# Moving column copies, stores and waits in a graph, attention and expert kernel

### Which function is being tuned?

```python
xn = layernorm(x)
# graph part: for both directions of the edges
m1 = segment_sum(relu((xn @ W1_1 + b1_1)[rows] + (xn @ W2_1 + b2_1)[cols]), rows)
m2 = segment_sum(relu((xn @ W1_2 + b1_2)[cols] + (xn @ W2_2 + b2_2)[rows]), cols)
gnn = relu(xn @ Wr + br + concat(m1, m2) @ Wo + bo)
# mix part: linear attention, 4 heads of 64
kv  = einsum('bhsd,bhse->bhde', layernorm(k), layernorm(v)) / S
mix = (q @ kv) @ wo.T + bo
x = x + gnn + mix
# experts: 8, top 1, capacity 977
h = layernorm(x); e = argmax(softmax(h @ gate_w + gate_b))
x = x + gate * (relu(h @ w1[e] + b1[e]) @ w2[e] + b2[e])
```

### Which lines change?

Six edits. The projection transposes into two banks in turn. ACT converts the source list before it issues its third `halves` store and the `dst` stores. In the edge stage ACT copies own columns for block i + 2 in chunk 3 (it was i + 1 in chunk 0), evicts the previous window in chunk 1 (was 0) and the new window in chunk 2 (was 1). PE computes the own rows in chunk 2 (was 1), and its spreads wait for each half of the previous addition. In the node stage ACT, not SyncE, issues the four stores of a tile.

```diff
-        p_T, p_g = p_one, p_col[:, 0:4, :]
+        p_T, p_g = (p_one, p_col[:, 4, :]), p_col[:, 0:4, :]
...
+            act.wait_ge(s_cols, 1)
+            nc.scalar.copy(ix.src[:, :], cols[:, RG * 128:RG * 128 + NT]).then_inc(s_src, 1)
             act.dma_start(hv[0:2 * RG * 128, :].rearrange("(g r h) n -> r g (h n)", r=128, h=2)[:, :, 128:256],
                           tiles[:, :, 0:128]).then_inc(s_recd, 16)
             for h in range(2):
                 act.dma_start(tabs.dst.rearrange("(g r h e) -> r g h e", r=128, h=2, e=64)[:, :, h, :],
                               recs[:, :, h, 1, :]).then_inc(s_rowd, 16)
-            act.wait_ge(s_cols, 1)
-            nc.scalar.copy(ix.src[:, :], cols[:, RG * 128:RG * 128 + NT]).then_inc(s_src, 1)
...
-                    if t >= 1:
-                        pe.wait_ge(s_xT, t)
+                    if t >= 2:
+                        pe.wait_ge(s_xT, t - 1)
...
                 relu(i, c)
-                if c == 0 and past(i, 1):
+                if c == 1 and past(i, 1):
                     evict(i - 1, 1 - b, j - 1 + b)
-                if c == 0 and more:
-                    take(i + 1)
-                if c == 1 and more:
+                if c == 2 and more:
                     high(i + 1, 1 - b)
+                if c == 3 and (not isinstance(i, int) or i + 2 <= LASTW):
+                    take(i + 2)
...
-                if c or past(i, 1):
-                    pe.wait_ge(s_add, 2 * q)
                 for u in range(NS):
                     strip = slice(u * W, (u + 1) * W)
+                    if u % 2 == 0 and (c or past(i, 1)):
+                        pe.wait_ge(s_add, 2 * q - 1 + u // 2)
...
-                    if c == 1:
+                    if c == 2:
                         own_rows(i + 1, 1 - b)
...
-                t = s - 4
-                if live(t):
-                    sp.wait_ge(s_ln, 4 * t + 4)
-                    for r in SPLIT:
-                        sp.dma_start(rows_n[r, bass.ds(t, 1), :], xr[r, c:c + 1, :, :].rearrange("p o k d -> p o (k d)")
-                                     ).then_inc(s_st[c], 16)
-                        sp.dma_start(rows_o[r, bass.ds(t, 1), :], xr[r, c:c + 1, 1, :]).then_inc(s_st[c], 16)
...
+                    act.wait_ge(s_ln, 4 * t + 4)
+                    for r in SPLIT:
+                        act.dma_start(rows_n[r, bass.ds(t, 1), :], xr[r, d:d + 1, :, :].rearrange("p o k d -> p o (k d)")
+                                      ).then_inc(s_st[d], 16)
+                        act.dma_start(rows_o[r, bass.ds(t, 1), :], xr[r, d:d + 1, 1, :]).then_inc(s_st[d], 16)
```

More of the change, by code:

```diff
@@ L351, in _ @@
                     act.wait_ge(s_T, t + 1)
-                    nc.scalar.copy(xT[:, :, t * P:(t + 1) * P], p_T[:, 0:2 * P].rearrange("p (k n) -> p k n", k=2)
+                    nc.scalar.copy(xT[:, :, t * P:(t + 1) * P], p_T[t % 2][:, 0:2 * P].rearrange("p (k n) -> p k n", k=2)
                                    ).then_inc(s_xT, 1)
@@ L515, in _ @@
                     pe.wait_ge(s_norm, t + 1)
-                    if t >= 1:
-                        pe.wait_ge(s_xT, t)
+                    if t >= 2:
+                        pe.wait_ge(s_xT, t - 1)
                     for k in range(2):
-                        last = nc.tensor.transpose(p_T[:, k * P:(k + 1) * P], xn[0:P, t % 2, k * 128:(k + 1) * 128],
+                        last = nc.tensor.transpose(p_T[t % 2][:, k * P:(k + 1) * P], xn[0:P, t % 2, k * 128:(k + 1) * 128],
                                                    ident[0:P, 0:P])
@@ L1059, in _ @@
             high(0, 0)
+            take(1)
             windows(act, step, gather_kv, fold, use_kv)
@@ L1430, in step @@
                     ex.load(sp, s - 4, s - 4)
-                t = s - 4
-                if live(t):
-                    sp.wait_ge(s_ln, 4 * t + 4)
-                    for r in SPLIT:
-                        sp.dma_start(rows_n[r, bass.ds(t, 1), :], xr[r, c:c + 1, :, :].rearrange("p o k d -> p o (k d)")
-                                     ).then_inc(s_st[c], 16)
-                        sp.dma_start(rows_o[r, bass.ds(t, 1), :], xr[r, c:c + 1, 1, :]).then_inc(s_st[c], 16)
             sp.dma_start(ex.b1r[:, :], a["L0_ffn_b1"].rearrange("e (f p) -> (e f) p", p=128)).then_inc(ex.s_b1, 16)
-            pipeline(sp, step, TT, 0, TT + 3, 4, 4)
-            for c in range(4):
-                sp.wait_ge(s_st[c], 64 * ((TT - c + 3) // 4))
+            pipeline(sp, step, TT, 0, TT - 1, 4, 4)
         @block.gpsimd
@@ L1504, in _, with step @@
         def _(act):
-            def step(s, b):
+            def step(s, c):
+                b, d = c % 2, (c - 1) % 4
                 t = s - 1
@@ L1526, in step @@
                                    ).then_inc(s_xTc, 1)
+                    act.wait_ge(s_ln, 4 * t + 4)
[3 more added lines that the diff above has]
+                        act.dma_start(rows_o[r, bass.ds(t, 1), :], xr[r, d:d + 1, 1, :]).then_inc(s_st[d], 16)
             act.wait_ge(s_const, 2)
-            pipeline(act, step, TT, -1, TT, 1)
+            pipeline(act, step, TT, -1, TT, 1, 4)
+            for c in range(4):
+                act.wait_ge(s_st[c], 64 * ((TT - c + 3) // 4))
         @block.tensor
```

### Where does the old version spend its time?

The page is one execution under the profiler, slowest core; times in us unless marked ns, Lnnn a source line. Parts: engine busy times, 40 slices in busy tenths (PEclk is TensorE's granted clock), DMA queues, the critical chain, the costliest instruction groups (busy, mean ns, idle before and its releaser), DMA issues. The chain is left out here.

```text
span 3092.0 us, 50568 instructions
## 1 busy us (share of the span) xinstructions
PE 2264.2 (73%) x12526; PEld 914.7 (30%) x12526; DVE 2019.1 (65%) x4007; ACT 1323.5 (43%) x2127; POOL 1800.5 (58%) x1921
## 2 busy tenths in 40 slices
PE   2867766677777777666766766777766774999997
PEld 1322211112222222211111111111115563676675
DVE  5778888877787777777777777667654555223222
ACT  1225555555545555445444445555542220333333
POOL 2637777677677777677777777777762332223222
PEclk7989999989889999989989989999988996999999
DMA  7468888777778888788888888888866552123320
GB/s 181 149 190 256 248 254 248 233 239 239 235 237 253 256 254 256 236 249 248 250 248 245 251 248 252 252 263 262 261 202 204 172 179 68 56 64 106 85 56 1
DMA packets 268922, 632.83 MB, mean 205 GB/s; under 512 B 70293, under 2 KB 126102, under 8 KB 268853
## 3 DMA queue, kind: packets, MB, share of 16 engines
q0 software_dynamic: 139360, 500.09, 53.6%
q1 hardware_dynamic: 110881, 126.74, 13.1%
q10 hardware_dynamic: 18612, 5.18, 0.8%
HBM read 559.65 MB, written 78.18 MB: 206 GB/s over the span
## 5 line engine op out<-in xcount | busy, mean ns | idle before, releaser
L746 POOL DMA_INDIRECT gb<-gtab,gidx x1616 | 1532.1, 948 | 621.8 <-issue 457.6
L992 ACT ACTIVATE gb<-gb 128x1024 f32<-128x1024 f32 x808 | 846.5, 1055 | 827.4 <-DVE gb L821 770.9
L821 DVE TENSOR_TENSOR gb<-gb,p_bc 128x1024 f32<-128x1024 f32 x808 | 949.5, 1216 | 349.5 <-PE p_bc L1076 228.8
L1076 PE MATMUL p_bc<-win,hotT 32*128 32x512 f32 x3232 | 475.2, 658 | 358.3 <-DVE gb L821 355.0
L1100 PE MATMUL p_win<-gb,edge_hot 128*32 128x512 f32 x3232 | 477.4, 665 | 3.1 <-ACT gb L992 3.1
L1087 PE MATMUL p_win<-ww,own 128*32 128x512 f32 x1616 | 268.5, 797 | 218.1 <-ACT own L1011 218.1
L1076 PEld LDWEIGHTS p_bc<-win,hotT 32*128 32x128 f32 x3232 | 130.4, 189 | 692.6 <-DVE gb L821 561.5
L830 DVE SCALAR_TENSOR_TENSOR equal<-gb,p_op 128x512 bf16<-128x512 int16 x404 | 274.1, 678 | 0.0
L1808 POOL DMA_INDIRECT out<-y,slot_out x64 | 65.9, 1030 | 342.1 <-DVE y L1895 325.9
L1938 PE MATMUL p_y<-w,hT 128*128 128x256 f32 x1024 | 222.4, 379 | 0.7 <-ACT hT L1826 0.7
L1926 PE MATMUL p_hid<-tokT,w 128*128 128x512 f32 (+1 forms) x512 | 211.1, 573 | 0.9 <-DVE tokT L1864 0.9
(11 more groups left out here) (263 smaller groups left out, 2212.9 us busy)
## 6 DMA issues: line engine op xcount, KB each, us to landing
gb<-gtab,gidx POOLq DMA_INDIRECT x1616
msum<-wres SPq DMA_DIRECT2D x388, 64.0 KB
w<-in_L_ffn_w SPq DMA_DIRECT2D x16, 1024.0 KB, 6.4
rows<-relrows SPq DMA_DIRECT2D x404, 32.0 KB
gtab<-gs SPq DMA_DIRECT2D x50, 224.0 KB
nparts<-msum SPq DMA_DIRECT2D x50, 224.0 KB
ntab<-xr SPq DMA_DIRECT2D x50, 224.0 KB
hktab<-hkst SPq DMA_DIRECT2D x50, 112.0 KB
```

Of the source, the lines that this page charges most:

```text
L746: pool.indirect_dma_start(gb[:, c, s, :], None, tabs.gather, bass.IndirectOffsetOnAxis(gidx[:, b, s, c:c + 1], 0)).then_inc(s_g[c], 16)
L821: V.tensor_tensor(gb[:, c, u, 0:2 * D], gb[:, c, u, 0:2 * D], p_bc[:, u, :], ALU.add).then_inc(s_add, 1)
L992: S.activation(gb[:, c, u, 0:2 * D], gb[:, c, u, 0:2 * D], ACT.Relu).then_inc(s_relu, 1)
L1076: last = T.matmul(p_bc[:, u, :], hotT[strip, b, c * 128:(c + 1) * 128], win[strip, b, :], start=True, stop=True)
```

### What were the times without the change?

| what | before |
| --- | --- |
| time, median of 3 | 3,094.05 us |
| profiled execution: its time / its span | 3,093.71 us / 3,092.0 us |
| busy PE / DVE / ACT / GpSimd | 2,264.2 / 2,019.1 / 1,323.5 / 1,800.5 us |
| gathers (L746): count, mean of one | 1616, 948 ns |
| additions (L821), relu (L992): mean of one | 1,216 ns, 1,055 ns |
| PE at 250:700 / 700:1300 / 1300:1900 / 1900:2350 us: granted clock | 0.96 / 0.91 / 0.90 / 0.87 |
| node stage, ACT per tile: the copies L1518 and L1525, the root L1511 | 0.58, 0.37, 0.29 us |
| node stage, SyncE per tile | 4 loads, 4 stores, 0.53 us apart |

### What did the forecast say?

The prediction took GpSimd's gathers to bound the edge blocks, about 2,090 us of the span. It subtracted 65 us (edge loop), 12 (node stage) and 7 (start) from 3,094, giving 3,010 us, between 2,970 and 3,062.

### Did it help?

New time over old: 0.9694, so faster.

The kernel after took 3,000.03 us (median of 4, from 2,996.07 to 3,004.39), the kernel before 3,093.84 us on the same chip: ratio 0.9694, 95% interval 0.9677 to 0.9711, 94 us less. The profiled execution took 2,999.8 us, its span is 2,998.0 us.

A forecast was written before the change was run, and what follows sets the result against it.

The forecast's parts named there:

- GpSimd as the bound: Edge blocks: GpSimd paces them; 1616 gathers at 1.25 us each, 404 chunks of four needing 2,020 us.
- The edge loop's term: Edge loop: columns copied two blocks ahead and spreads waiting for each half of the addition save 65 us together.
- The ceiling: Edge loop: beyond 2,020 us of gathers, the 109.5 us of waits for a buffer are all it can give.
- the discount for the clock: Edge loop: part of the 109.5 us stays, as PE at times runs at the lower clock level.
- The node stage's term: Node stage: SyncE's issues pace a tile at 4.34 us; ACT's chain makes it about 4.0, saving 12 us over 50 tiles.
- The start's term: Start: DVE's wait for the list conversion shrinks, but stores still precede ACT's first square root; 7 us saved.
- The second transposed bank: Projection: transposing into two banks in turn gives nothing, since PE streams already.
- The strongest way to a slower kernel: Node tiles take 5.5 us, later evictions hold PE, the loop gains nothing: about 3,145 us; slower given 0.05.

### Why was the prediction right, and where its reasons were off?

**Main cause of the outcome.** The kernel went from 3,094 to 3,000 us, and 64 of the 94 us came from the edge loop. There GpSimd paces, with 1616 gathers of 0.95 us and 0.30 us of issue each, and the loop's loss was the time by which a gather started later than that, mostly for want of its buffer: 76 us before, 11 after. The buffer was late because PE stood 204 us, 2.1 us in each block, waiting for ACT's copies of the own columns, right in front of the sums that free the buffer. Shown by runs: with the copies moved two blocks ahead and nothing else the kernel took 3,030.5 us against 3,104.8 (ratio 0.9759), the wait for columns was gone from each block, the edge stage was 68 us shorter and the loss 6 us; with the copies left one block ahead, and evictions and products one chunk later, so that the copies stood ahead of the eviction, it took 3,047.9 us (0.9818), and that wait was gone too.

**GpSimd as the bound: right.** The prediction gave the gathers a floor of 1616 x 1.25 = 2,020 us, and it held: from the first gather to the end of the last one passed 2,103 us before, 2,039 after, and 2,035 with the copies alone. Another 26 us lie between the last gather and the end of the stage, before and after. The idle time for issue stayed at 458 us over the whole kernel. The Trainium skill, "DMA: Bandwidth & Descriptors", section "SWDGE vs HWDGE vs iDMA", says that software on GpSimd computes the descriptors of the DMAs that GpSimd issues. The trace agrees as far as it goes: every gather holds the engine for 0.95 us, in each kernel.

**The edge loop's term, 65 us: measured 64, but its size was partly luck, and one of its two mechanisms did next to nothing.** The prediction named the late columns and the waits for each half of the addition side by side and did not price them apart. With the half waits alone the kernel took 3,093.3 us against 3,098.7, a ratio of 0.9986 whose interval reaches 1.0001, though PE's wait for additions fell from 343 to 84 us. With copies, evictions and own-row products moved and no half waits it took 3,034.5 us (0.9802), while that same wait rose from 343 to 410 us. Most of it was slack. The own-row wait was the smaller number and the costly one, because of what stands behind it in PE's order.

**The ceiling and what stays below it: the step that was wrong.** The prediction added the 109.5 us that the profile puts down to buffers to the 2,020 us, took them as all that the loop could give, and expected some 45 us to stay, for stretches in which TensorE runs at the lower of its two clock levels. But the 2,020 us hold 0.30 us of issue for every gather, and so do the 156 waits inside the 109.5 us: 47 us were counted twice. What could be gained was 76 us, 62 of them in waits for buffers and the rest in gaps that the profile puts down to issue. The whole change gained 65 of these, nearly all, so the discount for the clock stood in for the double count. The clock does not explain a remainder either: the run with the copies alone had the lower granted clock, 0.91, 0.89 and 0.85 over 250:700, 700:1300 and 1300:1900 us, against 0.94, 0.93 and 0.90 with evictions and products moved too, and the smaller loss, 6 against 14 us. In both, the largest gaps, 4.3 and 6.7 us, stand where the loop's attention piece changes over in the middle of the stage. DVE's wait for landing gathers rose from 108 us before to 130 after and 217 with the copies alone, and the mean of a gather stayed at 0.95 us.

**The node stage's term, 12 us: right mechanism, too small.** The prediction had SyncE's eight issues as the old pace (4.34 us a tile) and ACT's chain as the new one, about 4.0 us. The chain is what the trace shows, but it is shorter: the 50 tiles follow each other every 3.80 us on average (4.23 before). In one tile of 3.74 us, four issues lie 0.50 us apart, not 0.53, and 1.67 us pass from the root to the first store. The stage fell by 20.6 us, 0.41 us a tile and not 0.25; with the stores on ACT alone the same stage fell by 20.1 us and the kernel's ratio was 0.9947. The Trainium skill, "DMA: Bandwidth & Descriptors", section "Issuing engines are not separate DMA queues", says that starting DMAs from several engines saves only the time a sequencer needs to start them. The trace agrees: the same transfers, and the gain is the four issues that left SyncE's order.

**The start's term, 7 us: right mechanism, somewhat small.** It measured 11.2 us to the first gather, of which the list conversion alone gave 9.9 (that kernel's ratio was 0.9969). The limit was as forecast, ACT's stores ahead of its first square root. But the conversion did not push them back: the store behind it started 3.1 us later and took 5.71 us to issue where it had taken 8.80, so it ended at the same time, and the first root came at 51.2 us, 10.2 us earlier.

**The second transposed bank: nothing that can be seen, as forecast.** About 1.3 us is left for it, within the 3 us by which the first gather differs among kernels with an unchanged start; no run had it alone.

**The strongest way to a slower kernel: half of its mechanism is there, at a small price at most.** The prediction named evictions one chunk later that hold PE and eat the loop's gain, and stores on ACT that make a node tile take 5.5 us. PE does wait for the eviction that moved, 50 us in the kernel after against 19 with the copies alone. With copies, evictions and products moved the edge stage took 2,069.7 us, and 2,061.1 with the copies alone, so these moves may cost some 9 us; no run took them out of the whole change. A node tile became shorter, not longer.

The four parts, each measured alone, multiply to 0.9802 x 0.9986 x 0.9947 x 0.9969 = 0.971; the whole measured 0.9694, with an interval of 0.9677 to 0.9711. So the parts add up within the noise.

### What carries over to other kernels?

Find the engine that is never idle but for issue, take what its gaps hold beyond the usual issue time as the most that reordering can give (the waits as listed have that issue time in them), and follow each back to the instruction that stands in front of the releasing one. A long wait of another engine is worth nothing in itself: here 259 of 343 us of waiting taken away gave about 5 us, not clear of zero, and 204 us in front of the right instruction gave over 60. When an engine does nothing but issue transfers all through a stage, count issues per tile; moving half of them pays down to the pace of the chain that they join.

### What did the runs show that was not expected?

Splitting one wait in two, and nothing else, raised PE's busy time from 2,264.2 to 2,502.7 us with the same matmuls at nearly the same mean (658 and 653 ns for a spread's): time in which several matmuls overlap is counted once, so busy time is no measure of work done. And the kernel with the lowest mean clock of all, 0.883 over its span, ran its edge stage fastest (2,061 us), though one of its spread matmuls took 752 ns on average where it took 658 before.
